# Gates of the sparse layer read out by largest keys instead of eight comparisons with places

**Trace summary.** One profiled execution on the slowest core, in us unless ns is written; L12 is line 12 of the kernel. 1 busy time (PEld: TensorE's weight loads), 2 busy tenths in 40 slices (PEclk: granted clock), 3 DMA queues, 4 the chain that ended last, 5 costly groups with the idle time before them and its releaser, 6 DMA issues.

```text
span 2424.6 us, 42680 instructions
## 1 busy us (share of the span) xinstructions
PE 1615.3 (67%) x12646; PEld 1342.0 (55%) x12646; DVE 1600.4 (66%) x5151; ACT 879.9 (36%) x1814; POOL 1149.2 (47%) x1159
## 2 busy tenths in 40 slices
PE   4685999999988783467767766754766776677000
PEld 3564888888876562356656654542545665566000
DVE  5474555555546779657777767877986776777333
ACT  3574555555536552112212116733761221211000
POOL 1342000000003257777557637737754763764576
PEclk9896888888977887778887778876987887877555
DMA  8863777787824341489989846613446997987222
GB/s 325 229 146 55 149 129 136 137 136 130 137 47 122 92 120 63 139 265 321 293 267 290 267 161 131 123 27 94 131 124 177 319 312 247 297 267 234 88 58 55
DMA packets 363820, 414.72 MB, mean 171 GB/s; under 512 B 49668, under 2 KB 298440, under 8 KB 363592
## 3 DMA queue, kind: packets, MB, share of 16 engines
q1 hardware_dynamic: 281576, 323.85, 50.7%
q0 software_dynamic: 32768, 67.17, 9.4%
q10 hardware_dynamic: 49248, 20.99, 3.4%
HBM read 237.49 MB, written 174.33 MB: 170 GB/s over the span
## 4 chain that ended last, share of the span: by engine, by line
PE 43%; DVE 23%; POOL 11%; issue 9%; DMA 5%; ACT 4%; SPq 2%; DVEq 2%; ACTq 1%; POOLq 0%
PE bank L1160 8%; POOL slots_in L1094 5%; PE bank L970 5%; POOL yr L1108 5%; PE bank L958 5%; PE bank L982 4%; DVE ysum L1045 3%; DVE junk L834 3%; PE bank L1201 3%; PE bank L1193 2%; DVE score L1063 2%; DVE yg L1080 2%; DVEq L896 2%; DVE yr L1044 2%; PE bank L1168 1%
## 5 line engine op out<-in xcount | busy, mean ns | idle before, releaser
L1094 POOL DMA_INDIRECT slots_in<-xn_all,into x512 | 499.8, 976 | 296.2 <-issue 174.1
L1108 POOL DMA_INDIRECT yr<-slots_out,row x432 | 420.8, 974 | 280.6 <-issue 124.5
L958 PE MATMUL bank<-ident,xg 128*128 128x128 f32 x1152 | 197.9, 328 | 241.2 <-DVE half_T L1056 166.0
L958 PEld LDWEIGHTS bank<-ident,xg 128*128 128x128 f32 x1152 | 156.6, 167 | 263.9 <-issue 223.2
L1362 DVE SCALAR_TENSOR_TENSOR score<-score,causal 128x384 f32<-128x384 f32 x256 | 146.8, 615 | 219.0 <-ACT score L1263 219.0
L1005 ACT ACTIVATE half_T<-bank 128x512 f32<-128x512 f32 x144 | 86.0, 597 | 560.0 <-PE bank L958 388.9
L1080 DVE COPY yg<-bank 128x512 f32<-128x512 f32 x288 | 184.6, 684 | 155.6 <-PE bank L982 147.7
L1160 PE MATMUL bank<-v,score 128*128 128x65 f32 x1536 | 223.3, 302 | 39.5 <-DVE y_tok L1380 39.2
L1352 POOL TENSOR_TENSOR qk_parts<-qk_rest,qk_parts 128x512 bf16<-128x512 f32 x32 | 40.7, 1293 | 416.1 <-ACT qk_parts L1293 416.1
L1160 PEld LDWEIGHTS bank<-v,score 128*128 128x128 f32 x1536 | 211.1, 218 | 48.2 <-DVE score L1362 35.0
L970 PE MATMUL bank<-half_T,score 128*64 128x128 f32 x2304 | 207.0, 337 | 0.0
(11 more groups left out here) (205 smaller groups left out, 3491.8 us busy)
## 6 DMA issues: line engine op xcount, KB each, us to landing
xg<-slots_in SPq DMA_DIRECT2D x144, 512.0 KB
slots_out<-yg SPq DMA_DIRECT2D x144, 512.0 KB
spread<-roots SPq DMA_DIRECT2D x32, 1024.0 KB, 8.8
slots_in<-fill SPq DMA_DIRECT2D x16, 1536.0 KB, 5.5
slots_in<-fill SPq DMA_DIRECT2D x6, 3072.0 KB, 26.4
wd<-in_moe_experts ACTq DMA_DIRECT2D x576, 32.0 KB
wd<-in_moe_experts SPq DMA_DIRECT2D x576, 32.0 KB
bounce<-qk_parts SPq DMA_DIRECT2D x32, 384.0 KB, 2.8
```

The lines of the kernel that those rows point to most:

```text
L958: last = nc.tensor.transpose(bank[j // QUAD][:, (j % QUAD) * P:(j % QUAD + 1) * P], xg[:, G % 4, j * D:(j + 1) * D], ident[:])
L1094: nc.gpsimd.indirect_dma_start(slots_in, bass.IndirectOffsetOnAxis(into8[:, half, at:at + 1], 0), xn_all[:, own_tiles(r) + t, :], None).th ...
L1108: nc.gpsimd.indirect_dma_start(gathered_rows(u)[:, k, :], None, slots_out[half], bass.IndirectOffsetOnAxis(row8[:, half, at:at + 1], 0))\
```

**Timings so far.**

| what | value |
|---|---|
| median of 3 runs | 2422.92 us (2413.13 to 2428.72) |
| the profiled execution's own time | 2426.56 us |
| its span | 2424.6 us |
| busy PE / DVE / ACT / POOL | 67% / 66% / 36% / 47% of the span |
| DMA | 414.72 MB, mean 171 GB/s |
| costliest group of POOL | L1094, the scatter, 512 instructions, 499.8 us |
| the gates' line, L834, on DVE | 512 instructions, 165.1 us busy |
| L834 in the chain that ended last | 3% of the span |

**Reference program.**

```python
def _L1_ffn_ref(hidden_states, router_w, expert_bias, w_gate, w_down, w_gate_shared, w_down_shared):
    x = hidden_states.reshape(-1, H)
    logits = x @ router_w.T + expert_bias[None, :]
    probs = jax.nn.sigmoid(logits)
    top_w, top_idx = jax.lax.top_k(probs, TOP_K)
    top_w = top_w / (jnp.sum(top_w, axis=-1, keepdims=True) + 1e-09)
    top_w = top_w * ROUTED_SCALE
    combine = combine.at[jnp.arange(T)[:, None], top_idx].set(top_w)
    h1w = jax.nn.silu(jnp.einsum('th,eih->eti', x, w_gate)) * combine.T[:, :, None]
    routed = jnp.einsum('eti,ehi->th', h1w, w_down)
    ...
```

**Patch.** Instead of eight comparisons for a tile, the kernel makes keys and takes their eight largest values. A chosen expert's key is 65536 times its number, counted from 1, plus 16 bits of its gate; a not chosen one has the bits alone. As the gate is a 32-bit float, there are two rows of keys for a tile, one with the lower and one with the upper 16 bits. The places too rise with the number of the expert, so the eight largest keys come in the order of `place8`. Once for a round, the low 16 bits of both are cut out and joined to the gate's 32 bits. In round 2 the work of a tile lies at two of four heads (keys at one, the largest at the next) instead of at all four.

```diff
+        expert_key = sb("expert_key", [P, EXPERTS])
+        key8 = tot1[:, 3:5, :].rearrange("p k e -> p (k e)")[:, 0:2 * HALF_TILES * TOP].rearrange("p (w n) -> p w n", w=2)
...
-        def gates1_tile(c, s, r, t, ks=range(TOP)):
-            half = r % HALVES
-            if t % QUAD == 0 and ks[0] == 0:
+        def gates1_keys(c, s, r, t):
+            if t % QUAD == 0:
                 c.eng.wait_ge(s["sigmoid"], r * HQ + t // QUAD + 1)
-            for k in ks:
-                at = t * TOP + k
-                c.eng.wait_ge(s_dve, c.n - 3)
-                c.add(nc.vector.scalar_tensor_tensor(junk1[:, k % 4, :], place1[:, t, :], place8[:, half, at:at + 1],
-                                                     pick1[:, t, :], ALU.is_equal, ALU.mult,
-                                                     accum_out=gate8[:, half, at:at + 1]))
+            under = tot1[:, t % 2, :]
+            parts = pick1[:, t, :].bitcast(U16).rearrange("p (e w) -> p w e", w=2)
+            c.wait()
+            c.link(nc.vector.tensor_tensor(under, mask1[:, t, :], expert_key[:], ALU.mult))
+            c.add(nc.vector.tensor_tensor(junk1[:, 2 * (t % 2):2 * (t % 2) + 2, :], parts,
+                                          under.unsqueeze(1).broadcast_to([P, 2, EXPERTS]), ALU.add))
+
+        def gates1_best(c, r, t):
+            c.wait()
+            for w in range(2):
+                c.add(nc.vector.max(key8[:, w, t * TOP:(t + 1) * TOP], junk1[:, 2 * (t % 2) + w, :]))
+
+        def gates1_tile(c, s, r, t):
+            gates1_keys(c, s, r, t)
+            gates1_best(c, r, t)
 
         def gates1_sums(c, r):
             half = r % HALVES
             c.wait()
+            low, high = int8[:, 0, :], int8[:, 1, :]
+            c.add(nc.vector.tensor_copy(low, key8[:, 0, :]))
+            c.link(nc.vector.tensor_copy(high, key8[:, 1, :]))
+            c.add(nc.vector.tensor_scalar(low, low, 0xFFFF, 0, ALU.bitwise_and, ALU.logical_shift_left))
+            c.link(nc.vector.tensor_scalar(high, high, 0xFFFF, 16, ALU.bitwise_and, ALU.logical_shift_left))
+            c.link(nc.vector.tensor_tensor(gate8[:, half, :].bitcast(I32), high, low, ALU.bitwise_or))
...
+            c.link(nc.vector.tensor_tensor_scan(expert_key[:], ones_e[:], ones_e[:], 0.0, ALU.mult, ALU.add))
+            c.link(nc.vector.tensor_scalar(expert_key[:], expert_key[:], TURNED, None, ALU.mult))
...
-            attn1_vector(c, A1, 1, lambda k, h: gates1_tile(c, M1, 2, 2 * k + h // QUAD, range(2 * (h % QUAD), 2 * (h % QUAD) + 2)))
+            attn1_vector(c, A1, 1, lambda k, h: gates1_keys(c, M1, 2, 2 * k + h // QUAD) if h % QUAD == 0
+                         else gates1_best(c, 2, 2 * k + h // QUAD) if h % QUAD == 1 else None)
```

More of the change, by code:

```diff
@@ L152, in build @@
         bank = [ctx.enter_context(nc.psum_tensor(f"bank{i}", [P, 512], F32)) for i in range(8)]
-        I32 = mybir.dt.int32
+        I32, U16 = mybir.dt.int32, mybir.dt.uint16
         x = sb("x", [P, TILES, D])
```

**Predicted.** The prediction took nearly full DMA engines to bound the groups beside a scatter. It summed 3 us (round 2) + 2 x 9 us (rounds 1, 3) - 2 us (conversion) = 19 us, giving 2404 us, 2380 to 2420 us in eight of ten cases.

**Effect.** The edit saved 0.95% of the run time.

The changed kernel takes 2395.91 us (median of 4, 2389.57 to 2399.89), the kernel before beside it 2418.03 us. The ratio is 0.9905, with a 95% interval of 0.9877 to 0.9932: by the ratio about 23 us less, where 19 us were forecast. The profiled execution of the changed kernel has a span of 2394.1 us.

The account below looks back on a forecast made before the run.

Parts of the forecast that it names:

- the limit it named: Groups beside a scatter: the DMA engines, already at a share of 0.99 and 318 GB/s, let only about half the saving through.
- The price of a tile of 128 tokens: VectorE's gates: about 1.4 us a tile in place of 2.6 us, 1.2 us saved, 75 us of VectorE in all.
- Round 0, where the gates stand by themselves: Stretch before round 0's groups: it belongs to the scatter, so the saving only makes VectorE idle, 0 gained.
- Round 2, in the attention: Gates between attention heads: they hold 2.8% of 140 us, 4 us; halved and in larger lumps, about 3 us gained.
- Rounds 1 and 3, whose gates lie beside the groups of rounds 0 and 2: Gates beside groups and scatter: 19 us a round possible, about half, 9 us, counted because the DMA engines are nearly full.
- if the DMA share is no real limit, 38 us come through: Rounds 1 and 3: without a DMA limit their gates' full 38 us is gained, time near 2384 us.
- The other end, 2415 us if that limit is strict: Whole kernel: if the DMA share is a strict limit beside the scatter, the time is 2415 us.
- The way to the other side: DMA lets nothing through, matmul clock falls 0.83 towards 0.80 (some 6 us), lumps delay attention heads 5 us: 2434 us.
- The conversion: At each round's end: five short added instructions, about 1.3 us, costing 2 us in all on the path.

**Why the forecast of the time held while the limit it named was the wrong one.**

The main cause of the gain is VectorE's shorter gates: two rounds of 36 groups (of load, multiply and store) beside a scatter became 12 us shorter each (168.9 to 156.9 us, 168.9 to 157.2 us), and the attention that carries gates 6 us (109.9 to 104.1 us). What stopped the rest of VectorE's saving was SyncE's issuing of transfers. With four of its six transfers a group put together into two of the same bytes, the groups of round 0 took 136.2 us, and the kernel 2371.81 us in place of 2395.91 us.

- **The price of a tile of 128 tokens: nearly right.** It was put at 1.4 us in place of 2.6 us. The new instructions are busy 1.36 us. In round 0, where gates stand alone, 16 tiles took 40.3 us before and 23.8 us after, so 2.5 and 1.5 us a tile with the drains. The saving is 1.0 us a tile, not 1.2 us.
- **Round 0, where the gates stand by themselves: nothing gained, as forecast, but something was lost.** Counted from the first scatter instruction, the gates ended 18 us earlier and the router of the next round 17 us, but the groups start when the scatter is done. The scatter took 170.4 us in place of 168.1 us. It took 168.1 us or less in every kernel with the old gates there and 170.4 or 170.6 us in every one with the new. That is 2.3 us on the path, a term that the forecast did not have; the part on the hardware shows what held the scatter.
- **Round 2, in the attention: mis-sized, 3 us for 6 us.** The share of the gates in the chain of waits, 2.8% of 140 us, was taken as the most that they could give back. But VectorE had been busy 102 of 110 us there, and the chain counts only the pieces that were the last link. ScalarE's exponent (L1570, L1589 after) waits for a minimum that VectorE takes (L1661, L1680 after); that wait fell too, before and after:

```profile
ACT prob L1570 <- DVE least L1661: 18.8, 18, 5.9
```

```profile
ACT prob L1589 <- DVE least L1680: 10.2, 13, 5.6
```

We read this as the reason for the larger gain: with less gate work between, VectorE's minima came earlier. No run takes it apart further.
- **Rounds 1 and 3, whose gates lie beside the groups of rounds 0 and 2: near in size by luck, wrong in cause. This is the step that failed.** The forecast let about half of 19 us a round through, 9 us, on the ground that the DMA engines were full, at a share of 0.99 and 318 GB/s; the half was not worked out from anything. It measured 12 us. The DMA engines were not at a ceiling. With seven of eight scatters left out beside the groups the share fell to 0.82 to 0.84 and the groups of round 0 took 159.4 us, no less. With two fewer transfers and all scatters the engines moved 385 to 390 GB/s. The limit is SyncE: in the changed kernel it gives a group six transfers of 0.4 to 0.6 us and a table read, 4.7 us a group on average, and waited 1.7 us in 120 us. Its 36 loads of round 0 spread over 157 to 162 us, whatever the gates and the scatter, and over 130 us with the new gates and two transfers fewer. In the kernel before it was nearly as full: 159 us, with 5.6 us of waits in 120 us. Loads run up to four groups ahead, so VectorE made the groups trail behind: the last down product began 25 us after the last load, with the new gates 16 us. That difference, with loads that spread over 2 us less, is the 12 us.
- **The bound "if the DMA share is no real limit, 38 us come through": refuted as stated.** The share was no real limit, and 38 us still did not come through. (The other end, 2415 us if that limit is strict, was not worked out: with nothing let through the forecast's own terms, 3 - 2 us, give 2422 us.) With no gates at all beside the groups, which spares VectorE 83 us of work there where the new gates spare it about 32 us, the kernel took 2398.48 us, a ratio of 0.9906. Only with SyncE's issues cut as well did the new gates bring 42 us, which is the size of that bound.
- **The way to the other side, a matmul clock falling from 0.83 towards 0.80: did not come.** Over the four stretches of 30 us from 1070 to 1190 us the granted clock was 1.00, 0.83, 0.94 and 0.79, a mean of 0.89, where it had been 0.83 in each before.
- **The conversion: no cost.** 2 us were counted for five more instructions a round. In rounds 1 and 3 they stand where the next groups wait for their first loads, and that gap went from 21.0 to 20.6 us after round 0 and from 21.0 to 19.9 us after round 2.

By its terms the gain was larger than forecast: 24 us for 18 us from the groups, 6 us for 3 us from the attention, no cost for 2 us of conversion, against 2 us lost at the scatter. The sum of what was seen is -12 - 12 - 6 + 2 = -28 us. The whole kernel showed 23 us (0.9877 to 0.9932, that is 16 to 30 us). The terms come from single traces, in which untouched stretches move by up to 4.4 us; the few us between are not assigned.

How the two limits hide each other is shown by four kernels. Two fetches fewer for SyncE bring 9 us with the old gates, 24 us with the new. The new gates bring 23 us with SyncE's six transfers, 42 us with four (2413.91 to 2371.81 us). Past that the next wait shows: the pause between the groups of round 0 and those of round 1 grows from 20.6 to 31.3 us, as the loads of round 1 wait for its scatter.

The Trainium skill, page Perfetto Trace Analysis, section What "DMA-bound" means, names as separate cases full DMA engines and an issuing engine whose track is solid with DMA instructions. By that rule this trace is the second case and agrees: SyncE waited 1.7 us in the 120 us from 1070 to 1190 us. The page DMA: Bandwidth & Descriptors of the Trainium skill, section Issuing engines are not separate DMA queues, says that the time a sequencer takes to start a DMA "is usually small relative to the DMA itself". The trace agrees for each transfer alone: issuing a store took 0.6 us, and its landing 4.2 to 5.7 us after that in the longest pieces of the chain. But landings overlap and one engine's issues do not, and six of them with a table read, 4.7 us a group, set the pace.

**What to carry to other kernels.**

When VectorE or the matmuls lead the chain of waits in a stage with loads ahead, look at how long the queue that issues the transfers goes without waiting. If it issues almost without pause, it is likely the next limit, and the chain may not show it until the first limit is lifted: here SyncE had 2% of the chain before. A DMA share near 1 isn't proof of full engines: take the traffic away, or the issues, and see which moves the pace. An engine that is nearly always busy in a stage can give back more than its share of the chain: here 6 us for a share worth 4 us.

**What the runs showed of the hardware that was not expected.**

The mean busy share of the DMA engines was no scale with a fixed end: 0.99 went with 318 GB/s before, 1.05 with 390 GB/s in the kernel with new gates and two issues fewer, in the same stage and with packets of nearly the same mean size (1.5 KB).

VectorE's new gates slowed GpSimd's scatter in round 0. Instructions of the scatter between 934 and 950 us, beside round 0's gates, in the kernel before and in the changed one (ns min/median/max):

```profile
L1094 POOL DMA_INDIRECT slots_in<-xn_all,into x13: 954/958/977, 934.0 to 949.2; - x13
```

```profile
L1113 POOL DMA_INDIRECT slots_in<-xn_all,into x12: 959/1167/1239, 933.4 to 949.3; - x12
```

One takes 1.17 us in place of 0.96 us. Two scatter instructions of the changed kernel and the sums (L839, 320 wide) that ran as they began (start us, us):

```profile
937.42 1.17 POOL L1113 DMA_INDIRECT slots_in<-xn_all,into  x1 [0.30 <-issue]
938.90 1.17 POOL L1113 DMA_INDIRECT slots_in<-xn_all,into  x1 [0.30 <-issue]
```

```profile
937.27 0.49 DVE L839 TENSOR_TENSOR junk<-pick,tot 128x320 f32<-128x320 uint16 x1
...
938.74 0.49 DVE L839 TENSOR_TENSOR junk<-pick,tot 128x320 f32<-128x320 uint16 x1
```

All eight traces together point to the sum. Take the scatter instructions that began while a given instruction ran on VectorE, with it still running 125 ns later (the figure that fits best). Beside the sum, 62 of 71 took longer by just what the sum then had left, within 15 ns, up to 1.24 us in all. Beside the product of mask and keys it was 12 of 17, beside the two MAX8 none of 28, and beside the old comparisons 28 of 273. In round 0 the tiles' gates follow each other every 1.49 us. The first five scatter instructions beside them took 0.96 us; then one met a sum, the next began 1.45 to 1.55 us later and met the next tile's, and so on twelve times. In the other rounds, where a tile's gates stand alone (one after every second group, or spread over the attention's heads), the scatter did not fall into step: of 24, 32 and 22 instructions beside gates in rounds 1, 2 and 3 of the changed kernel, 3, 7 and none took over 1.1 us.

The Trainium skill, page SBUF — State Buffer, section Who interferes with whom, says that a VectorE instruction with two SBUF inputs contends with a GpSimd instruction that reads SBUF. The trace agrees for the sum and the product, 62 of 71 and 12 of 17. The old comparisons read two tensors in SBUF too and showed it in 28 of 273 only; why they did so seldom stays open.

The granted clock of the matmul engine was higher where more matmuls were done: 0.83 with 236 to 240 of them in 30 us before, 0.94 with 281 to 296 in the run with new gates and two issues fewer. Both are means between the levels of 1.2 and 2.4 GHz, the second nearer to 2.4 GHz. Whether the work raised the clock or the clock let more work through was not separated. In that run the groups of round 0 took 29 us less than with the old gates and the same two issues fewer (136.2 for 165.6 us), more than the 16 us that VectorE saves in 16 tiles. A faster matmul, 0.083 us busy for each in place of 0.098 us, may account for some of it; how much was not separated.
